# Spreading the gates of two head pairs at a time on 64-row tiles

## The diff under test

Two head pairs (a quad) are taken together. A quad's 16 steps alternate between its two pairs, each with its own order of experts. The gates of the two pairs lie in rows 0 to 63 and 64 to 127 of the same block; the selection products now use only those 64 rows each, two products one after the other into two of four banks (bank 3 is new), every second step. To free bank 3, the last attention tile's output goes to banks 4, 5 and 2, and the tails of the first two quarters use one bank for the hidden layer, each hidden product waiting for the ReLU before it. The tails' steps are moved a little.

```diff
+        def o_bank_of(i):
+            return (4, 5, 2) if i == TILES - 1 else (2, 3, 4)
...
-        ORDER = (0, 3, 4, 1, 5, 6, 2, 7)
+        ORDER = ((0, 3, 4, 1, 5, 6, 2, 7), (3, 0, 4, 5, 1, 6, 7, 2))
...
+        def step(s):
+
+            quad, j = s // (2 * E), s % (2 * E)
+            return quad, j % 2, ORDER[j % 2][j // 2]
+
         def direct(s):
 
-            return ORDER[s % E] < DIRECT
+            return step(s)[2] < DIRECT
...
-        BC = [ps[:, 1, :], ps[:, 6, :], ps[:, 7, :]]
+        BC = [ps[:, 1, :], ps[:, 6, :], ps[:, 7, :], ps[:, 3, :]]
 
         def tail_banks(n):
 
-            a, h0, h1 = (1, 6, 7) if n == QUARTERS - 1 else (4, 2, 3)
+            a, h0, h1 = (1, 6, 7) if n == QUARTERS - 1 else (4, 2, 3) if n == QUARTERS - 2 else (4, 2, 2)
...
-            def spread(hf, s):
-                if s >= 3:
+            def spread_two(hf, s):
+                if s >= 4:
                     pe.wait_ge(p_gm.sem, p_gm.at(hf, s - 2))
-                pe.matmul(BC[s % 3], sel[:, s // E % 2 * E + ORDER[s % E], :],
-                          goT_all[:, s // 16, hf * HTOK:(hf + 1) * HTOK],
-                          start=True, stop=True).then_inc(p_bc.sem, 1)
+                for k in (s, s + 1):
+                    quad, pair, e = step(k)
+                    rows = slice(HD * pair, HD * pair + HD)
+                    pe.matmul(BC[k % 4], sel[rows, pair * E + e, :],
+                              goT_all[rows, quad, hf * HTOK:(hf + 1) * HTOK], start=True,
+                              stop=True).then_inc(p_bc.sem, 1)
...
-                for s in range(AHEAD):
-                    spread(hf, s)
+                for s in range(0, AHEAD, 2):
+                    spread_two(hf, s)
                 for s in range(STEPS + LATE):
-                    if s + AHEAD < STEPS:
-                        spread(hf, s + AHEAD)
+                    if s % 2 == 0 and s + AHEAD < STEPS:
+                        spread_two(hf, s + AHEAD)
                     if s < STEPS:
-                        if hf == 0 and s % E == 0:
-                            pe.wait_ge(wo_split.sem, s // E + 1)
+                        if hf == 0 and s % (2 * E) == 0:
+                            pe.wait_ge(wo_split.sem, 2 * (s // (2 * E)) + 2)
                         main(hf, s)
...
             def tail_hidden(n, k):
                 if k == 0:
                     pe.wait_ge(*t_y1.at(n))
-                if k >= 2:
+                if n < QUARTERS - 2 and k >= 1:
+                    pe.wait_ge(*t_relu.at(n, k))
+                if n >= QUARTERS - 2 and k >= 2:
                     pe.wait_ge(*t_relu.at(n, k - 1))
...
-                    dve.tensor_tensor(g_ring[s % RING], BC[s % 3],
-                                      oT_all[:, s // E, hf * HTOK:(hf + 1) * HTOK], ALU.mult).then_inc(p_gm.sem, 1)
+                    quad, pair, e = step(s)
+                    dve.tensor_tensor(g_ring[s % RING], BC[s % 4],
+                                      oT_all[:, 2 * quad + pair, hf * HTOK:(hf + 1) * HTOK],
+                                      ALU.mult).then_inc(p_gm.sem, 1)
```

More of the change, by code:

```diff
@@ L299, in proj, with o_banks @@
             return (T, A)[half].rearrange("p (h n) -> p h n", h=H)
-        def o_banks():
-            return (ps[:, 2:4, 0:7 * (HD + 1)].rearrange("p a (h d) -> p a h d", h=7),
-                    ps[:, 4, 0:2 * (HD + 1)].rearrange("p (h d) -> p h d", h=2))
+        def o_bank_of(i):
+            return (4, 5, 2) if i == TILES - 1 else (2, 3, 4)
+        def o_banks(i):
+            a, _, c = o_bank_of(i)
+            return (ps[:, a:a + 2, 0:7 * (HD + 1)].rearrange("p a (h d) -> p a h d", h=7),
+                    ps[:, c, 0:2 * (HD + 1)].rearrange("p (h d) -> p h d", h=2))
         def gt_bank(i):
@@ L358, in early_tails @@
             for n in range(2):
-                if s - TAIL_SHIFT * n in at:
-                    tail(n, at.index(s - TAIL_SHIFT * n))
+                for k, t in at:
+                    if s - TAIL_SHIFT * n == t:
+                        tail(n, k)
         def late_tails(steps, tail):
@@ L366, in late_tails @@
                 tail(QUARTERS - 1, k)
+        def step(s):
+            quad, j = s // (2 * E), s % (2 * E)
+            return quad, j % 2, ORDER[j % 2][j // 2]
         def direct(s):
-            return ORDER[s % E] < DIRECT
+            return step(s)[2] < DIRECT
         def splits(s):
             return sum(not direct(t) for t in range(s + 1))
+        LAST_SPLIT = max(s for s in range(STEPS) if not direct(s))
         t_acc, t_rt, t_bn, t_mv = [quarter_sem(*a) for a in (("t_acc",), ("t_rt",), ("t_bn", QT), ("t_mv", QT))]
@@ L624, in d_values @@
                         h, rows = (n + H // 2 * b) % H, slice(SEQ * b, SEQ * b + SEQ)
-                        mm = pe.matmul(ps[rows, 2 + h // 7, (HD + 1) * (h % 7):(HD + 1) * (h % 7 + 1)],
+                        mm = pe.matmul(ps[rows, o_bank_of(i)[h // 7], (HD + 1) * (h % 7):(HD + 1) * (h % 7 + 1)],
                                        att[rows, h, :], v[rows, h, :], start=True, stop=True)
@@ L724, in _ @@
             tile(TILES - 1, TILES - 2, None, None)
-            def spread(hf, s):
-                if s >= 3:
+            def spread_two(hf, s):
+                if s >= 4:
                     pe.wait_ge(p_gm.sem, p_gm.at(hf, s - 2))
-                pe.matmul(BC[s % 3], sel[:, s // E % 2 * E + ORDER[s % E], :],
-                          goT_all[:, s // 16, hf * HTOK:(hf + 1) * HTOK],
-                          start=True, stop=True).then_inc(p_bc.sem, 1)
+                for k in (s, s + 1):
[4 more added lines that the diff above has]
+                              stop=True).then_inc(p_bc.sem, 1)
             def main(hf, s):
-                hp, e = s // E, ORDER[s % E]
+                quad, pair, e = step(s)
+                hp = 2 * quad + pair
                 if direct(s):
@@ L750, in low @@
                 q = splits(s) - 1
+                quad, pair, e = step(s)
                 pe.wait_ge(p_lo.sem, p_lo.at(hf, q + 1))
-                pe.matmul(acc[hf], wo_part[0][:, s // E, ORDER[s % E], :], g_lo[:, q % 4, :], start=False,
-                          stop=(s == STEPS - 1), skip_group_check=True).then_inc(p_low.sem, 1)
+                pe.matmul(acc[hf], wo_part[0][:, 2 * quad + pair, e, :], g_lo[:, q % 4, :], start=False,
+                          stop=(s == LAST_SPLIT), skip_group_check=True).then_inc(p_low.sem, 1)
             def experts(hf, beside):
@@ L836, in _ @@
             pe.wait_ge(f_got.sem, f_got.at(last))
-            experts(1, lambda s: early_tails(s, (1, 7, 14, 15, 16, 17, 18, 19, 20, 21, 24), tail))
+            experts(1, lambda s: early_tails(s, (
+                (0, 1), (1, 7), (2, 14), (3, 16), (6, 17), (4, 18), (7, 19), (5, 20), (8, 21), (9, 22), (10, 25)), tail))
             late_tails(11, tail)
@@ L942, in d_o_out @@
                 act.wait_ge(f_rcs.sem, f_rcs.at(i))
-                wide_o, last_o = o_banks()
+                wide_o, last_o = o_banks(i)
                 act.activation(o_sb[:, 0:14, :].rearrange("p (a h) d -> p a h d", a=2), wide_o[:, :, :, 0:HD],
@@ L1111, in _ @@
             tail_take(1)
-            experts(1, lambda s: early_tails(s, (13, 16, 17, 18, 19), tail))
+            experts(1, lambda s: early_tails(s, ((0, 13), (1, 16), (2, 18), (3, 20), (4, 22)), tail))
             tail_take(2)
@@ L1474, in _ @@
             tail_bias()
-            experts(1, lambda s: early_tails(s, (5, 9, 25, 29, 30, 31), tail))
+            experts(1, lambda s: early_tails(s, ((0, 5), (1, 9), (2, 25), (3, 29), (4, 30), (5, 31)), tail))
             late_tails(6, tail)
@@ L1606, in _ @@
             experts(0, lambda s: None)
-            experts(1, lambda s: early_tails(s, (4, 27), tail))
+            experts(1, lambda s: early_tails(s, ((0, 4), (1, 27)), tail))
             late_tails(2, tail)
```

## The program it belongs to

```python
H, P, E, K, F = (16, 64, 8, 2, 512)          # D = 128, 1024 tokens
...
att = softmax(einsum('bhsp,bhtp->bhst', q, k) / sqrt(P))
o = einsum('bhst,bhtp->bhsp', att, v)
go = _gate(x, Wsel_o)                        # sigmoid times the mask of the top two, per head and expert
return einsum('bhsp,bhse,hepd->bsd', o, go, Wo)
...
src = _ln(src + src2, ln1_g, ln1_b)
src = _ln(src + relu(src @ W1 + b1) @ W2 + b2, ln2_g, ln2_b)
```

## The kernel as it stood

| what | before |
|---|---|
| time, median of 3 | 463.69 us |
| the profiled execution's own time | 465.39 us |
| span of its trace | 463.6 us |
| TensorE busy | 414.6 us (89%) |
| VectorE busy | 338.4 us (73%) |
| GpSimd busy | 323.4 us (70%), of which low parts (line 1596): 71.3 + 34.5 us, 80 of them |
| ScalarE busy | 226.4 us (49%) |
| spreads (line 729) | 128, from 295.8 to 436.5 us of the span |

### Profiler output for the unedited kernel

One profiled execution on the slowest core, in us unless ns is written; L12 is line 12 of the kernel. 1 busy time (PEld: TensorE's weight loads), 2 busy tenths in 40 slices (PEclk: granted clock), 3 DMA queues, 4 the chain that ended last, 5 costly groups with the idle time before them and its releaser, 6 DMA issues.

```text
span 463.6 us, 8749 instructions
## 1 busy us (share of the span) xinstructions
PE 414.6 (89%) x3288; PEld 290.6 (63%) x3288; DVE 338.4 (73%) x646; ACT 226.4 (49%) x570; POOL 323.4 (70%) x383
## 2 busy tenths in 40 slices
PE   0864699999999999999998989789999999999965
PEld 0553378688687786886877657445555556556543
DVE  2535788889888888898888876477877685885723
ACT  1386337547566485474564535445443344254331
POOL 4124477877777778778788979757897696796621
PEclk9955779999999999999999999889999999999979
DMA  8900000000000000000020035300000000000000
GB/s 292 363 2 1 1 1 1 1 1 2 2 1 1 1 3 1 3 1 3 1 91 1 2 95 177 93 1 1 0 1 0 1 2 0 1 12 1 1 12 23
DMA packets 5306, 13.91 MB, mean 30 GB/s; under 512 B 784, under 2 KB 1936, under 8 KB 5264
## 3 DMA queue, kind: packets, MB, share of 16 engines
q1 hardware_dynamic: 5264, 13.35, 8.4%
HBM read 12.83 MB, written 0.52 MB: 29 GB/s over the span
## 4 chain that ended last, share of the span: by engine, by line
PE 70%; DVE 10%; POOL 10%; ACT 5%; issue 3%; DMA 1%; DVEq 0%; SPq 0%; POOLq 0%; ACTq 0%
PE ps L738 8%; PE ps L729 6%; PE ps L557 5%; PE ps L559 5%; PE ps L558 5%; PE ps L752 4%; PE ps L540 4%; PE ps L745 4%; PE ps L744 4%; PE ps L625 4%; POOL gy L1530 3%; PE ps L475 3%; PE ps L565 3%; PE ps L590 3%; POOL gy L1532 2%
## 5 line engine op out<-in xcount | busy, mean ns | idle before, releaser
L1243 DVE TENSOR_TENSOR gy<-ps,gate 128x512 f32<-128x512 f32 x128 | 85.3, 684 | 24.7 <-PE ps L559 14.5
L1530 POOL TENSOR_TENSOR gy<-gy 128x512 f32<-128x512 f32 x64 | 83.7, 1308 | 16.5 <-DVE gy L1243 16.4
L1596 POOL TENSOR_TENSOR g_lo<-gy,g_hi 128x512 fp32r<-128x512 f32 x54 | 71.3, 1333 | 24.1 <-ACT g_hi L1070 23.7
L1462 DVE TENSOR_TENSOR gy<-ps,oT_all 128x512 f32<-128x512 f32 x88 | 59.3, 686 | 26.4 <-PE ps L729 22.7
L1070 ACT ACTIVATE g_hi<-gy 128x512 fp32r<-128x512 f32 x54 | 33.9, 630 | 54.9 <-DVE gy L1462 42.8
L557 PE MATMUL ps<-wv_hi,srcT_hi 128*128 128x512 f32 x128 | 59.4, 464 | 1.3 <-issue 0.6
L729 PE MATMUL ps<-goT_all,late_w 128*128 128x512 bf16 x128 | 50.2, 398 | 3.1 <-DVE gy L1462 3.1
L1532 POOL TENSOR_TENSOR gy<-gy 128x256 f32<-128x256 f32 x64 | 48.4, 756 | 5.0
L558 PE MATMUL ps<-wv_lo,srcT_hi 128*128 128x512 f32 x128 | 51.5, 403 | 0.0
L559 PE MATMUL ps<-wv_hi,srcT_lo 128*128 128x512 f32 x128 | 51.5, 402 | 0.0
L744 PE MATMUL ps<-g_hi,wo_lo 128*128 128x512 f32 x80 | 45.7, 572 | 0.5 <-ACT g_hi L1070 0.5
(11 more groups left out here) (206 smaller groups left out, 876.8 us busy)
## 6 DMA issues: line engine op xcount, KB each, us to landing
oT_all<-in_Wv SPq DMA_DIRECT2D x8, 512.0 KB, 11.3
big_w<-in_Wo SPq DMA_DIRECT2D x8, 512.0 KB, 3.5
x_all<-in_x SPq DMA_DIRECT2D x1, 512.0 KB, 3.6
c_all<-in_ctx SPq DMA_DIRECT2D x1, 512.0 KB, 4.4
gy<-in_mask SPq DMA_DIRECT2D x1, 512.0 KB, 6.4
Wq_sb<-in_Wq SPq DMA_DIRECT2D x1, 512.0 KB, 7.2
Wk_sb<-in_Wk SPq DMA_DIRECT2D x1, 512.0 KB, 8.0
late_w<-in_const_sel SPq DMA_DIRECT2D x1, 512.0 KB, 3.4
```

The source lines that it names most:

```text
L1243: dve.tensor_tensor(gy[:, h % 4], Y[h % 2].rearrange("p (e n) -> p e n", e=E), gate[:, i % 2, 0, h, :].unsqueeze(2).broadcast_to([P, E, HD ...
L1462: dve.tensor_tensor(g_ring[s % RING], BC[s % 3], oT_all[:, s // E, hf * HTOK:(hf + 1) * HTOK], ALU.mult).then_inc(p_gm.sem, 1)
L1530: pool.tensor_tensor(g[:, :, 0:4, :], g[:, :, 0:4, :], g[:, :, 4:8, :], ALU.add).then_inc(f_es.sem, 1)
L1596: pool.tensor_tensor(g_lo[:, q % 4, :], g_ring[s % RING], g_hi[:, q % 4, :].bitcast(F32), ALU.subtract).then_inc(p_lo.sem, 1)
```

## Expected

TensorE was taken to bound the output phase; 64 pairs at 0.53 us plus 0.03 to 0.05, against 0.46, lose 0.07 to 0.12 us each, 5 to 8 us in all, giving 469 us, 8 in 10 between 460 and 482.

## Measured

The edit cost 0.65% of the run time.

The changed kernel takes 467.7 us (median of 14 runs, 466.2 to 471.52) against 465.18 us before, timed beside it (14 runs, 463.52 to 466.55). The ratio is 1.0065, with a 95% interval of 1.0046 to 1.0084: about 3 us slower (the medians differ by 2.5 us).

The account below looks back on a forecast made before the run.

Parts of the forecast that it names:

- Slower: Whole kernel: the case that the changed kernel takes longer than before, given a chance of 0.60.
- within half a per cent: Whole kernel: the case that its time stays within half a per cent of before, chance 0.18.
- TensorE paces the phase: Output phase: TensorE's pieces follow without a hole in the chain of waits; a spread holds the path for 0.23 us.
- the two tiles overlap fully: Spreads on two row halves: full overlap makes 0.46 us per two steps 0.23, saving 14.7 us over 64 pairs.
- switching in and out eats this saving: Around each pair: 0.10 us lost going in, 0.10 for weights not loaded ahead, 0.1 estimated for emptying the array.
- The pair was forecast at 0.53 us: Two spreads with their switches on TensorE: 0.10 + 0.23 + 0.10 + 0.10 = 0.53 us, against 0.46 before.
- a later start of the second tile: Within each pair of spreads: 0.03 to 0.05 us more, as an estimate, on top of 0.53 us.
- The 0.1 us for emptying the array: Behind each pair of spreads: another 0.1 us estimated for emptying the array, as on the way in.
- "Nothing" for the new order, the fourth bank and the single hidden bank: Step order, fourth bank and early tails' single hidden bank: said to lie beside the path, given no effect.
- The prediction's way to a gain: Pairs of spreads: shorter emptying, next weights loaded behind them; a pair costs 0.10 + 0.23, saving 8 us, ending at 455.

## Review

### Why the prediction was right

The forecast was 469 us, slower, between 460 and 482; measured were 467.7 us, 0.65% slower (0.46 to 0.84).

The mechanism held, and the size of the loss did not quite: the forecast was 5.3 us above the 463.69 us known at the time, and 2.5 to 3.0 us came. That 469 lies so near 467.7 is partly luck, because the kernel before took 465.18 us when it was timed beside the changed one. "Slower" and not "within half a per cent" was also a narrow thing, with an interval that begins at 0.46%.

The main cause of the loss is the change of the array's tiling around every pair of spreads (the products that lay a step's gates on the partitions of their heads). In the changed kernel two spreads and their two switches hold TensorE for 0.53 us: 0.10 us empty on the way in, 0.32 us from the pair's start to the next weight load (0.22 for both products side by side and, as read here, 0.10 to empty the array), and 0.11 us of a weight load that is no longer hidden behind the product before. Two spreads on the full array take 0.46. TensorE is the engine on the path of this phase, and there are 64 pairs. With the spreads put back on all 128 rows and everything else of the change left in, the kernel took 463.88 us, 0.9975 of the kernel before, where the changed one is at 1.0065: 4.2 us (give or take 1.4) come from the tiling, against 64 x 0.07 = 4.5 from the trace.

Point by point:

- That TensorE paces the phase held: a loss of 0.07 us a pair in its timeline came out as 4.34 us between the changed kernel's two halves of the output phase (148.70 us) and those of the kernel with the spreads back on all rows.
- That the two tiles overlap fully held. With both spreads of a pair on the same 64 rows (a kernel that leaves out the second pair's gates) the kernel took 480.85 us in its one run, so the overlap is worth 13.2 us (12.1 by the two halves in the traces), close to the 14.7 that the prediction gave for a full overlap.
- That switching in and out eats this saving held, and is the step that decided. Between the kernel with both spreads on one row half (480.85 us) and the one on all rows (463.88 us) only the switches and the tile differ: 17.0 us (16.4 by the two halves in the traces), 0.27 us for one trip in and out, against the 0.21 us that a pair's overlap wins. The difference of the two sums, 3.8 us by the medians, is the distance between the changed kernel and the one on all rows by construction, and no further proof.
- The pair was forecast at 0.53 us and a further 0.03 to 0.05 for a later start of the second tile. That extra term had no row behind it, and no run shows it: the two spreads start 0.003 to 0.004 us apart, and the pair measures 0.53 with everything in it. It made the loss 5 to 8 us where the tiling costs 4 to 4.5. The 0.1 us for emptying the array was an estimate too, and fits.
- "Nothing" for the new order, the fourth bank and the single hidden bank was slightly off: with the tiling undone the kernel is 0.25% faster than before (interval 0.02% to 0.49%), 1.26 us over the two halves in the traces. Which of the three gives it was not tried. With it, 4.2 us of tiling became 3.0 us of loss.
- The prediction's way to a gain, a shorter emptying and the next weights loaded behind the spreads, did not occur: behind all 60 groups of spreads in the trace the next weights were loaded 0.317 us or more after the last pair began, none earlier.

The Trainium skill, "TensorEngine Tiling (Array Packing)", section "Key Properties", says that tiles work in parallel and that a change of tiling mode drains the engine. The trace agrees with both: 0.32 us from the start of two 64-row products to the next weight load, against 0.53 us when both are on the same rows, and 0.10 us of nothing ahead of them. The same page's "Theoretical Speedup" gives up to 2x for a small dimension of at most 64; of the pair alone that is what was seen (0.22 for two products in place of 0.46), of the kernel it was a loss.

An attempt to halve the number of switches, with four spreads issued together, did not pay: a group cost 0.73 us for four, as worked out, but as the four banks were returned at once TensorE was idle ahead of the spreads for 15.5 us and not 5.2, and the kernel took 473.77 us.

### What to carry to other kernels

Price a tiled product with its switches, not by its own columns: here a trip into 64-row tiles and back cost 0.27 us, more than one 512-column product of 0.22 us, so two such products between full-array products lost; four together won in the timeline (0.73 us against 4 x 0.23), though not in time. Read both halves of a switch from products that the kernel already has: the hole ahead of a tiled product, and the distance of the first two full products behind it, gave, with 0.1 us estimated for emptying the array, the pair's 0.53 us before the change was run. When spreads or loads are bundled to save switches, look first at who must hand the buffers back: that bundle of four cost more in waiting than it saved.

### What the runs showed of the hardware

- Two bf16 products of 64 rows by 128 columns, on the two row halves and into different banks, run fully side by side: 0.32 us from their start to the next weight load, against 0.53 when both are on the same rows.
- The next full-array weight load never began under the tiled products: it came 0.32, 0.53 and 0.54 us after the start of two overlapped, two serial and four tiled products (0.22, 0.45 and 0.45 us of columns). Behind full-array spreads it began under the second one, 0.23 us after the pair's start. A load that is otherwise hidden then shows 0.10 to 0.11 us.
- The busy time of these products halved (50.2 to 25.1 us) while the kernel got slower. The holes of a switch do not show as idle either: TensorE reads as busy for 54.00 of the 54.00 us from 316 to 370 us in the changed kernel, because a product's record runs on for 0.16 us past its columns and covers a hole of 0.10. Only distances between starts show them.
